# Writing out all 41 attention steps of a small language-model tower

**Profiler page.** One profiled execution on the slowest core, in us unless ns is written; L12 is line 12 of the kernel. 1 busy time (PEld: TensorE's weight loads), 2 busy tenths in 40 slices (PEclk: granted clock), 3 DMA queues, 4 the chain that ended last, 5 costly groups with the idle time before them and its releaser, 6 DMA issues.

```text
span 707.9 us, 18160 instructions
## 1 busy us (share of the span) xinstructions
PE 604.6 (85%) x4522; PEld 404.5 (57%) x4523; DVE 527.1 (74%) x2219; ACT 466.9 (66%) x1107; POOL 299.1 (42%) x512
## 2 busy tenths in 40 slices
PE   3879999887996998789699899989629999999948
PEld 2647767665774766567467677767414444444423
DVE  4367888876885887588678888888575777777776
ACT  1338778765784786567478778878816777777700
POOL 5222365553563555356355566554657720000000
PEclk9989999998999999899899999999958999999979
DMA  2453333342333233233324334231035642222107
GB/s 56 144 118 79 82 101 105 83 96 57 96 107 84 74 83 93 57 92 102 90 63 101 79 96 115 60 83 53 31 112 166 165 113 69 67 67 68 36 1 237
DMA packets 109141, 63.39 MB, mean 90 GB/s; under 512 B 14326, under 2 KB 105987, under 8 KB 109083
## 3 DMA queue, kind: packets, MB, share of 16 engines
q1 hardware_dynamic: 100594, 49.61, 27.0%
q0 software_dynamic: 6176, 12.66, 5.8%
q10 hardware_dynamic: 2313, 0.53, 0.3%
HBM read 23.87 MB, written 13.71 MB: 53 GB/s over the span
## 4 chain that ended last, share of the span: by engine, by line
PE 55%; DVE 23%; issue 13%; DMA 2%; SPq 2%; ACT 1%; DVEq 1%; ACTq 1%; POOL 1%
PE ps_score L594 9%; PE ps_turn L594 9%; DVE scored L969 7%; PE ps_turn L1146 7%; PE ps_score L1132 5%; PE ps_val L1169 5%; PE bank_b L1238 4%; PE ps_turn L1154 3%; DVE hres L1053 3%; SPq L674 2%; DVE xn L1061 2%; PE bank_b L1278 2%; DVE row_max L969 2%; PE bank_c L1250 2%; DVE stats L1070 2%
## 5 line engine op out<-in xcount | busy, mean ns | idle before, releaser
L969 DVE CUSTOM_DVE_ANT_0 scored<-ps_score,arena 128x256 f32<-128x256 f32 x512 | 201.0, 414 | 51.7 <-PE ps_score L1132 26.1
L826 ACT ACTIVATE probs<-ps_turn 128x512 f32<-128x512 f32 x256 | 149.9, 603 | 73.3 <-PE ps_turn L1146 54.1
L1146 PE MATMUL ps_turn<-ident,scored 128*128 128x128 f32 x1024 | 156.9, 276 | 0.7 <-ACT probs L826 0.6
L749 POOL DMA_INDIRECT expert_rows<-xn,slot_i x128 | 127.5, 996 | 70.7 <-issue 43.3
L529 DVE TENSOR_TENSOR scored<-scored,probs 128x512 f32 x144 | 99.7, 693 | 44.5 <-ACT probs L447 44.5
L1146 PEld LDWEIGHTS ps_turn<-ident,scored 128*128 128x128 f32 x1024 | 120.6, 143 | 7.5 <-ACT probs L826 1.4
L1132 PE MATMUL ps_score<-arena 96*128 96x256 bf16 x512 | 100.9, 280 | 22.6 <-DVE row_max L969 19.7
L818 ACT ACTIVATE scored<-scored,minus_max 128x256 f32<-128x256 f32 x256 | 115.6, 505 | 0.0
L594 PE MATMUL ps_score<-w1T,probs 128*128 x144 | 73.8, 608 | 0.2 <-ACT probs L441 0.2
L594 PE MATMUL ps_turn<-w1T,probs 128*128 x144 | 72.4, 599 | 0.0
L1132 PEld LDWEIGHTS ps_score<-arena 96*128 96x128 bf16 x512 | 38.3, 99 | 56.9 <-DVE row_max L969 33.2
(11 more groups left out here) (218 smaller groups left out, 1005.2 us busy)
## 6 DMA issues: line engine op xcount, KB each, us to landing
arena<-qk_part SPq DMA_DIRECT2D x384, 64.0 KB
probs<-expert_rows SPq DMA_DIRECT2D x72, 64.0 KB, 1.8
xnT<-expert_rows SPq DMA_DIRECT2D x72, 64.0 KB, 1.8
tok<-in_x SPq DMA_DIRECT2D x32, 128.0 KB, 3.5
w_in<-in_L_ffn_w SPq DMA_DIRECT2D x32, 128.0 KB, 3.3
arena<-in_L_ffn_w POOLq DMA_DIRECT2D x64, 64.0 KB, 2.2
out<-hres SPq DMA_DIRECT2D x16, 256.0 KB, 2.2
expert_rows<-xn,slot_i POOLq DMA_INDIRECT x128
```

The lines of the kernel that those rows point to most:

```text
L749: g.indirect_dma_start(expert_rows[0:ZERO_ROW, :], bass.IndirectOffsetOnAxis(slot_i[b.par][:, c:c + 1], 0), xn2[b.par][:, t, :], None).the ...
L826: act.activation(probs[:, h, :], ps_turn[h % 2][:, :], ACT.Exp).then_inc(S["exp_done"], 1)
L969: v.tensor_tensor_reduce(scored[:, b.par, h, t * T:(t + 1) * T], ps_score[h % 2][:, t * T:(t + 1) * T], bias[:, h, u:u + T], 1.0, LOW, ALU ...
L1146: mm = pe.matmul(bank[:, j * T + t * P:j * T + (t + 1) * P], scored[:, b.par, h, t * T + j * P:t * T + (j + 1) * P], ident[:, :], start=(j ...
```

**Timings so far.**

- median of 3 runs: 707.97 us (707.75 to 711.18)
- profiled execution: its time, its span: 709.56 us, 707.9 us
- mean granted TensorE clock: 0.954 of full speed
- TensorE busy: 604.6 us (85%), 4522 matmuls
- VectorE busy: 527.1 us (74%), 2219 instructions
- ScalarE busy: 466.9 us (66%), 1107 instructions
- GpSimd busy: 299.1 us (42%), 512 instructions
- chain that ended last: PE 55%, DVE 23%, issue 13%
- instruction queues: q14: 44 packets, 0.36 MB; q8: 14 packets, 0.23 MB

**Computes.**

```python
h = relu(grouped_conv(emb_table[x], conv_w))             # (32, 256, 128)
n = layernorm(h)
q, k, v = n @ Wq.T, n @ Wk.T, n @ Wv.T                   # 8 heads of 16
attn = softmax(q @ k.T * 16 ** -0.5 + bias[rel])
h = h + attn @ v
t = layernorm(h).reshape(-1, 128)                        # 8192 tokens
top_vals, top_idx = top_k(t @ gate_weight.T, 2)          # of 16 experts
h_mean = mean over an expert's tokens of silu(t @ w1[e].T)
y_mean = h_mean @ w2[e].T
out = h + softmax(top_vals) @ y_mean[top_idx]
```

**Patch.** The loop over batches is taken out, and each of the 41 steps is written out with a constant batch number on all five engines. With it go the registers and the increments of `settled` with their two semaphores. The instructions on data, their order and the waits stay as they are; the semaphore counts that they wait for become constants.

```diff
-LOOP_FROM, LOOP_TO = 4, 28
...
-def settled(eng, passed, b):
-
-    if not isinstance(b.n, int):
-        eng.sem_inc(passed, 1)
...
-    def __init__(self, quad, off, in_loop):
-        self.n = off + 4 * quad
-        self.par = off % 2
-        self.quarter = off % 4
-        self.half = off // 2 + 2 * quad
-        self.live = in_loop or 0 <= off < BATCH
-
-
-def run_steps(eng, step, loop_to=LOOP_TO):
-
-    for s in range(FIRST_STEP, LOOP_FROM):
-        step(lambda d: Batch(0, s + d, False))
-    with eng.Fori(LOOP_FROM // 4, loop_to // 4) as quad:
-        for u in range(4):
-            step(lambda d: Batch(quad, u + d, True))
-    for s in range(loop_to, LAST_STEP + 1):
-        step(lambda d: Batch(0, s + d, False))
...
+    def __init__(self, n):
+        self.n = n
+        self.par = n % 2
+        self.quarter = n % 4
+        self.half = n // 2
+        self.live = 0 <= n < BATCH
+
+
+def run_steps(step):
+
+    for s in range(FIRST_STEP, LAST_STEP + 1):
+        step(lambda d: Batch(s + d))
...
-                settled(v, S["vector_passed"], b)
...
-                            settled(g, S["pool_passed"], b)
...
-            run_steps(sp, step, LOOP_TO - 4)
+            run_steps(step)
```

More of the change, by code:

```diff
@@ L69 @@
 FIRST_STEP, LAST_STEP = -6, BATCH + 2
-LOOP_FROM, LOOP_TO = 4, 28
 BIAS_STEP = -2
-def settled(eng, passed, b):
-    if not isinstance(b.n, int):
-        eng.sem_inc(passed, 1)
 class Batch:
-    def __init__(self, quad, off, in_loop):
-        self.n = off + 4 * quad
-        self.par = off % 2
-        self.quarter = off % 4
-        self.half = off // 2 + 2 * quad
-        self.live = in_loop or 0 <= off < BATCH
-def run_steps(eng, step, loop_to=LOOP_TO):
-    for s in range(FIRST_STEP, LOOP_FROM):
-        step(lambda d: Batch(0, s + d, False))
-    with eng.Fori(LOOP_FROM // 4, loop_to // 4) as quad:
-        for u in range(4):
-            step(lambda d: Batch(quad, u + d, True))
-    for s in range(loop_to, LAST_STEP + 1):
-        step(lambda d: Batch(0, s + d, False))
-def written_out(batch, n):
-    return isinstance(batch.n, int) and batch.n == n
+    def __init__(self, n):
[7 more added lines that the diff above has]
+        step(lambda d: Batch(s + d))
 def run_turns(eng, turn):
@@ L282, in tower_kernel @@
         rank_mm slot_dve rstd_pool rstd2_pool count_dve""".split()
-        names += ["vector_passed", "pool_passed"]
         S = {n: sem(n) for n in names}
@@ L650, in step @@
             def step(at):
-                if written_out(at(0), BIAS_STEP - 1):
+                if at(0).n == BIAS_STEP - 1:
                     shift_bias()
@@ L792, in step @@
                                     ALU.mult).then_inc(S["minus_max_done"], 1)
-            run_steps(g, step)
+            run_steps(step)
             finish_gpsimd(g)
@@ L805, in bias_piece @@
                 def bias_piece(i):
-                    if written_out(at(0), BIAS_STEP):
+                    if at(0).n == BIAS_STEP:
                         act.wait_ge(S["bias_ps"], i + 1)
@@ L867, in step @@
                 bias_piece(1)
-                if written_out(at(0), BATCH):
+                if at(0).n == BATCH:
                     zero_sums(act, 5, ZERO_PARTS)
@@ L891, in step @@
                 bias_piece(5)
-            run_steps(act, step)
+            run_steps(step)
             finish_scalar(act)
@@ L975, in tile_of @@
                     return hres[:, bass.ds(NT * b.n + t, 1), :].rearrange("p t d -> p (t d)")
-                if written_out(at(1), 0):
+                if at(1).n == 0:
                     v.wait_ge(S["bias_done"], 6)
@@ L1007, in step @@
                                     qk_part[b.par][:, :, 0, :], ALU.subtract).then_inc(S["rest_done"], 1)
-                if written_out(at(0), BATCH + 1):
+                if at(0).n == BATCH + 1:
                     zero_sums(v, 0, 5)
@@ L1072, in step @@
                     v.wait_ge(S["ln2_dve"], LN2 * b.n + NT)
-                    settled(v, S["vector_passed"], b)
                     for t in range(NT):
                         v.bn_aggr(moments2[:, t, :], stats2[:, t, :]).then_inc(S["ln2_dve"], 1)
-            run_steps(v, step, LOOP_TO - 4)
+            run_steps(step)
             finish_vector(v)
@@ L1106, in bias_piece @@
                 def bias_piece(i):
-                    if not written_out(at(0), BIAS_STEP):
+                    if not at(0).n == BIAS_STEP:
                         return
@@ L1313, in step @@
                     mm.then_inc(S["rank_mm"], 1)
-            run_steps(pe, step)
+            run_steps(step)
             finish_tensor(pe)
```

**Predicted.** The prediction took the attention ring of TensorE, VectorE and ScalarE as the limit, no engine alone. Saving 34.9 us (20.9 waits, 6.4 slower steps, some 7.6 refilling) gave 673 us, range 668 to 682 us, 8 times in 10.

**After the run.** Change in run time: -4.9%.

The kernel with every step written out takes 674.12 us in the median (672.7 to 674.48) against 708.34 us (707.75 to 711.18) for the one with the loop: a ratio of 0.9509, 95% interval 0.949 to 0.9527, faster by 34.2 us. The profiled execution took 673.87 us, its span is 672.2 us.

The account below looks back on a forecast made before the run.

Parts of the forecast that it names:

- what is left runs like the steps that were already written out: Attention steps: twenty steps should take 20 x 13.58 = 271.6 us instead of 306.51 us, 34.9 us less.
- The share of the waits, 20.9 us: VectorE's eight "issue" waits at its loop's four turns back, 20.9 us in all, should go.
- The slower steps, 20 x 0.32 = 6.4 us: Ordinary attention loop steps take 13.90 us against 13.58 us written out; twenty of them should save 6.4 us.
- The refilling of the ring behind each turn back, 7.6 us: TensorE, VectorE and ScalarE's ring fills again behind VectorE's turns back, some 7.6 us, partly at a granted clock of 0.92.
- nothing is added for TensorE's last turn back: TensorE's last turn back, between the ends of the two loops, shows no cost, so no saving was counted for it.
- "A long straight program can't be brought in fast enough": Rival: each of twenty steps pays a 5.46 us pair of issue waits, 109 us, about 782 us; chance of slower 0.03.

**Why the prediction was right.**

The main cause: at each of the four turns back of its loop over four steps VectorE, on which each attention step depends (TensorE, VectorE and ScalarE hand scores, transposes and exponentials round a ring), stood still for 3.1 to 3.6 us and again for 1.8 to 2.0 us, 20.9 us in all. Written out, it has none of these waits. With VectorE's loop alone put back the kernel took 710.62 us, the whole time of before; with VectorE alone written out and the other four engines still looping it took 675.03 us, as good as the 674.12 us of the change. The waits went with the length of the body, as far as two kernels show: with half the body (213 recorded instructions from branch to branch instead of 416, those on registers and semaphores counted) and nine turns back instead of four the waits shrank from 5.2 us to 0.47 us a turn, and with the short body padded to 417 instructions a turn back again cost 4.8 us more than a padded step without one. The padding lengthened the time of a turn as well, to about 57 us, so on VectorE alone length and time are not separated; three other engines turned back after 63 us over shorter bodies (154, 119 and 80 recorded instructions), and their next instruction came within 0.31 us.

Point by point:

- **That what is left runs like the steps that were already written out: right.** The forecast was 673 us, from twenty steps of 13.58 us instead of the 306.51 us that they took; measured were 674.12 us and 271.61 us for those twenty steps, so 34.90 us were saved there where 34.9 had been worked out. The comparison could be so exact because the kernel before held both forms of the same step, and the price of a written-out step could be read from its own trace. The total rests on this difference alone; the three terms that it was split into could be off without moving it. One thing the forecast does not say: the step of 13.58 us that it took as written out, step 26, was so on VectorE and SyncE only, while TensorE, ScalarE and GpSimd were still in their loops, which end behind step 27. So it priced the loss of VectorE's loop, and that this is the whole price was settled by the kernel in which VectorE alone is written out (675.03 us).
- **The share of the waits, 20.9 us: right.** All eight vanished, and the loop on VectorE alone brought 20.7 us of them back.
- **The slower steps, 20 x 0.32 = 6.4 us: right in size, and now split.** The extra increments alone, without loop or registers, made a step 13.80 us instead of 13.58 us and cost 4.0 us. What remains, about 0.1 us a step, is what the registers' work may take; no run had it alone.
- **The refilling of the ring behind each turn back, 7.6 us: worked out as a remainder, and it is one still.** The granted TensorE clock was below full in the turn-back step of 20.47 us, 0.92 in the mean: TensorE had been busy for only 1.02 us of the 3.60 us from 218.9 to 222.5, in VectorE's first wait, and its granted clock was 0.50 from 225.1 to 228.5 us. In the same step it is 1.00 now. TensorE was busy for 1.29 us longer there than in an ordinary loop step (14.12 - 12.83); the share of the clock in the 7.6 us was not measured by itself.
- **That nothing is added for TensorE's last turn back, since it shows no cost: right, and it holds for all turns back of the other four engines.** With the other four looping and VectorE not, eighteen steps in a row, turns back included, took 13.58 us each. TensorE's loop is much longer than VectorE's, about 1,100 recorded instructions a turn, and its first instruction behind the turn back came 0.27 to 0.30 us after the branch. So a body of about 1,100 recorded instructions turned back in 0.30 us on TensorE, where 416 on VectorE cost 5.2 us of waits. The bodies of the other three are shorter than VectorE's half-length one (154, 119 and 80 recorded instructions), and their next instruction came within 0.31 us.
- **"A long straight program can't be brought in fast enough", the way to 782 us: did not happen.** In the written-out kernel no score instruction of VectorE waits for "issue", though the queues moved 0.84 MB of instructions instead of 0.59 MB. The steps 6, 11 and 26 take 13.58 us each there.

The forecast said what the waits cost and not why they were there. The traces show packets of kind instruction that go with the waits. The packets of q14, the queue whose load changes with VectorE's code (0.42 MB with the four-step loop, 0.21 MB with the two-step one), hold 8.2 KB each (0.28 MB / 34 in the kernel after); those of q8 are twice as long (0.56 MB / 34). In the kernel with VectorE alone written out, eight of them came on q14 between 154 and 344 us, one every 27.1 us, and in that time VectorE ran two steps or 130 recorded instructions. What a packet carries is not recorded, so no run shows why the branch waits. By body, 416 and 417 recorded instructions waited on VectorE (5.2 and 4.8 us a turn back), 213 did not but for 0.47 us, and about 1,100 on TensorE did not either (0.27 to 0.30 us). Between 213 and 416 on VectorE no length was tried.

The wait comes as a pair, 3.1 to 3.6 us at the branch and 1.8 to 2.0 us a few instructions later, and each of the two has a packet of q14 ahead of its end. In the kernel before VectorE branched at 218.87 us, and its score instructions came at 222.57 and 224.88 us. The queue q14 moved one packet between 218.9 and 221 us, none between 221 and 222.5 us, and the next between 222.5 and 225 us:

```profile
q14 instruction: 1, 0.01, 1.0%
...
q14 instruction: 1, 0.01, 1.1%
```

So it is at all seventeen turns back recorded with a wait of some us (four in the kernel before, four with VectorE alone looping, nine in the padded loop): the first packet starts 1.0 to 1.5 us after the branch, the second 2.4 to 2.9 us after the first, and each wait ends 1.8 to 2.1 us after its packet has started (at the turn back above the packets start at 220.25 and 222.91 us, and the next recorded instructions of VectorE at 222.29 and 224.88 us). In the half-length loop no packet of q14 starts in the 3 us behind any of its nine turns back. Left open is why the second wait comes only four recorded instructions behind the first; a loop that starts elsewhere in the program was not tried.

**To carry to other kernels.**

Look at the engine that sets the step for idle time that ends in "issue" and comes once a turn: here it was paid at each turn back, 5.2 us of it, and a body half as long removed all but 0.47 us of that without writing the program out (683.3 us with half the body, 674.12 us with none of the loop, 708.92 us with the long one). What counts is which engine's turn back waits, and that the step depends on it: TensorE and ScalarE stand on the same ring, and their loops could have stayed, as could those of the other two, since their next instruction came within 0.31 us at each turn back. Where a kernel already has a few written-out steps, the difference between them and the loop's steps is the price of the loop, and can be read before anything is changed.

**Unexpected on the hardware.**

Increments of a semaphore that stand by themselves on VectorE were not cheap where many followed each other: 2,040 of them stood 0.093 us apart in the median and cost 234 us with what hung on them (908.03 - 674.12). Fourteen a step (280 in twenty steps), between instructions on data, had cost only 0.22 us a step (with GpSimd's eight), less than a fifth of that each; 202 of the 280 start while an earlier VectorE instruction on data is still running. The expectation of 0.018 us each, taken from the scattered ones and counting 13 of them, missed the price of a row of them by a factor of five. In a padded step TensorE also had a lower granted clock, 0.77 against 1.00 (the mean of a stretch at 1.00 up to 268.98 us and one at 0.50 behind it); while VectorE went through its row of increments, from 266.0 to 275.4 us, TensorE was busy for 0.90 us of 9.40 us. A stretch of that kernel, and the chain that ended last:

```profile
254.11:279.19 25.08, 14.28 (x126) 11.01 (x125) 12.02 (x61) 10.92 (x26) 8.09 (x14) 0.77 0.20 54
...
PE 47%; DVE 21%; issue 21%; DVEq 5%; SPq 2%; DMA 2%; ACT 1%; ACTq 0%; POOL 0%
```

TensorE was busy for 14.28 us there, at a granted clock of 0.77, with the same matmuls that take 12.45 us at 1.00 in the written-out kernel's steps. How much of the 234 us the clock makes was not measured. On the chain that ended last TensorE's share is about as long in both kernels, 47% of 905.9 us and 63% of 672.2 us, which speaks for little.
